# Edge attributes turned to feature rows in the plan's stage, and loaded by layer 0 as they are

### What does this kernel compute?

```python
def reference(x, src, dst, edge_attr_16, ...):
    h = relu(layernorm(x))
    # layer 0
    feats = concatenate([edge_attr_16, h[src], h[dst]], axis=-1)
    m = relu(feats @ msg_w1 + msg_b1)
    msgs = (m @ msg_w2 + msg_b2) @ msg_w3 + msg_b3
    g = relu(msgs @ ag_w1 + ag_b1)
    gate = ((g @ ag_w2 + ag_b2) @ ag_w3 + ag_b3)[:, 0]
    attn = softmax of gate over the edges of each receiver
    aggr = segment_sum(attn[:, None] * msgs, dst)
    x = x + update(concatenate([h, aggr], axis=-1))
    # layer 1: two attention convolutions without edge attributes
    x = x + layer1(relu(layernorm(x)))
    return x
```

### Which lines change?

The split now goes in ten blocks of 5000 consecutive edges, and makes each of the three parts once. TensorE turns the block in the planning stage, 125 edges at a time with 48 rows out of each turn; ScalarE copies eight turns at a time out of PSUM into `cols`, and three transfers write the copies of the parts, which makes `attr_dram` 96 rows by edges. TensorE's turns stand between its products for the plan: two blocks ahead of the first, two ahead of the second, six ahead of the last. In layer 0 the load of a step takes a block of 96 rows by 128 edges straight into `attr_t`; the turn on TensorE, the copy on ScalarE and the buffers for them are gone, and so are two pairs of lag in the engines' order. A slot of `attr_t` is now free for its next load when the products that read it are done.

```diff
--- before.py
+++ after.py
...
 STACK = PARTS * DE
-STACK_BLOCKS = 8
+STACK_BLOCKS = 10
+TURN = 8
 TOTAL_PAIRS = STEPS // 2
...
...
     with Stage(nc, "stack") as st2, Stage(nc, "plan") as st:
-        load_stack, stack_weights, stack_pool, stack_act = stack_attributes(nc, c, st2, attr)
+        load_stack, stack_weights, stack_pool, stack_act, stack_turn = stack_attributes(nc, c, st2, attr)
         ends = st.sb("ends", [P, KB * P], I32)
...
...
                 v.tensor_scalar(at[:], tile[0:1, :], float(width), None, ALU.mult)
-            v.tensor_scalar(c.chunk_at[:], chunk[0:1, :], float(P * STACK), None, ALU.mult)
+            v.tensor_scalar(c.chunk_at[:], chunk[0:1, :], float(P), None, ALU.mult)
             dve.wait_ge(s_slots, 1)
...
...
         def _(pe):
+            for n in range(2):
+                stack_turn(pe, n)
             pe.wait_ge(s_counted, TILES - 1)
             nc.tensor.matmul(ps_count[:], c.ones[:], count[:], start=True, stop=True).then_inc(s_total, 1)
+            for n in range(2, 4):
+                stack_turn(pe, n)
             pe.wait_ge(s_picked, KB)
...
...
                 last.then_inc(s_turned, 1)
+            for n in range(4, STACK_BLOCKS):
+                stack_turn(pe, n)
             pe.wait_ge(s_flag, 1)
...
...
         prod = st.sb("prod", [P, 2, 2, D])
-        attr = st.sb("attr", [P, PAIRS, 2, STACK], BF16)
         attr_t = st.sb("attr_t", [STACK, PAIRS, 2 * P], BF16)
...
         p_gate = [st.ps(f"gate{i}", [P, 4 * P]) for i in range(2)]
-        p_attr = st.ps("attr_ps", [STACK, 4 * P], BF16)
         s_got = [st.sem(f"got{k}") for k in range(PAIRS)]
...
         s_index, s_hot, s_dst, s_sum, s_clear = (st.sem(n) for n in ("index", "hot", "dst", "sum", "clear"))
-        s_aturn, s_attr_t, s_hturn, s_hid_t = (st.sem(n) for n in ("aturn", "attr_t", "hturn", "hid_t"))
+        s_hturn, s_hid_t = st.sem("hturn"), st.sem("hid_t")
         s_gmm, s_score = st.sem("gmm"), st.sem("score")
...
...
                 if messages and k % 2 == 0:
-                    sp_chunk[:] = load_four(nc, SP, c.chunk_at, 2 * q, CHUNKS * P * STACK)
+                    sp_chunk[:] = load_four(nc, SP, c.chunk_at, 2 * q, CHUNKS * P)
                 if k % 2 == 0:
...
                     if messages:
-                        need(sp, s_aturn, q - PAIRS + 2)
+                        need(sp, s_dst, q - PAIRS + 2)
                     half = it * (PAIRS // 2) + k // 2
...
                     for j in range(2):
-                        of = c.attr_dram[bass.ds(sp_chunk[k % 2 * 2 + j], P * STACK)]
-                        sp.dma_start(attr[:, k, j, :], of.rearrange("(p d) -> p d", p=P)).then_inc(s_attr[k], 16)
+                        sp.dma_start(attr_t[:, k, j * P:(j + 1) * P],
+                                     c.attr_dram[:, bass.ds(sp_chunk[k % 2 * 2 + j], P)]).then_inc(s_attr[k], 16)
...
...
-            def turn_attr(it, k):
-                q = it * PAIRS + k
-                pe.wait_ge(s_attr[k], 32 * it + 32)
-                need(pe, s_attr_t, q)
-                for j in range(2):
-                    last = nc.tensor.transpose(p_attr[:, j * P:(j + 1) * P], attr[:, k, j, :], c.ident_bf[:])
-                last.then_inc(s_aturn, 1)
-
             def pick(it, k):
...
...
                 if messages:
-                    pe.wait_ge(s_attr_t, q + 1)
+                    pe.wait_ge(s_attr[k], 32 * it + 32)
                 for j in range(2):
...
...
             if messages:
-                skewed(pe, [(4, gate_hidden), (3, turn_hidden), (2, pick), (0, turn_attr)], 4)
+                skewed(pe, [(2, gate_hidden), (1, turn_hidden), (0, pick)], 2)
             else:
...
             def _(act):
-                def keep_attr(it, k):
-                    q = it * PAIRS + k
-                    act.wait_ge(s_aturn, q + 1)
-                    need(act, s_dst, q - PAIRS + 1)
-                    nc.scalar.copy(attr_t[:, k, :], p_attr[:, 0:2 * P]).then_inc(s_attr_t, 1)
-
                 def relu_hidden(it, k):
...
...
-                skewed(act, [(3, relu_hidden), (3, lambda it, k: store(act, it, k)), (0, keep_attr)], 3)
+                skewed(act, [(0, relu_hidden), (0, lambda it, k: store(act, it, k))], 0)
...
...
     ROWS_IN = P - 3
-    EDGES = E // ROWS_IN // STACK_BLOCKS
+    EACH = E // STACK_BLOCKS
+    EDGES = EACH // ROWS_IN
+    TURNS = EDGES // TURN
+    BEHIND = (CHUNKS + 1) * P - E
     x = st.sb("x", [ROWS_IN, STACK_BLOCKS, EDGES, DE])
     rest = st.sb("rest", [ROWS_IN, 2, EDGES, DE])
-    parts = st.sb("parts", [ROWS_IN, 2, EDGES, STACK], BF16)
-    zeros = st.sb("zeros", [P, 2 * STACK], BF16)
+    parts = st.sb("parts", [ROWS_IN, 2, EDGES, 3, DE], BF16)
+    cols = st.sb("cols", [3 * DE, 2, EACH], BF16)
+    zeros = st.sb("zeros", [STACK, BEHIND], BF16)
     w_rest = st.sb("w_rest", [DE, HM])
     w_part = st.sb("w_part", [DE, 3, HM], BF16)
+    p_turn = [st.ps(f"turn{i}", [3 * DE, 8 * P], BF16) for i in range(2)]
     s_out = [st.sem(f"out{i}") for i in range(2)]
     s_x = [st.sem(f"x{n}") for n in range(STACK_BLOCKS)]
-    s_hi, s_rest, s_mid, s_low, s_copy, s_w, s_wout, s_zero, s_tail = (
-        st.sem(n) for n in ("hi", "rest_s", "mid", "low", "copy", "w", "wout", "zero", "tail"))
-    rows = c.attr_dram[0:E * STACK].rearrange("(p b e d) -> b p e d", b=STACK_BLOCKS, e=EDGES, d=STACK)
-    behind = (CHUNKS + 1) * P - E
-
-    def part(i, n):
-        return parts[:, i, :, n * DE:(n + 1) * DE]
+    s_hi, s_rest, s_mid, s_low, s_turn, s_cols, s_w, s_wout, s_zero, s_tail = (
+        st.sem(n) for n in ("hi", "rest_s", "mid", "low", "turn", "cols_s", "w", "wout", "zero", "tail"))
...
         for n in range(STACK_BLOCKS):
-            sp.dma_start(x[:, n, :, :], attr.rearrange("(p b e) d -> b p e d", b=STACK_BLOCKS, e=EDGES)[n]
+            sp.dma_start(x[:, n, :, :], attr.rearrange("(b p e) d -> b p e d", b=STACK_BLOCKS, e=EDGES)[n]
                          ).then_inc(s_x[n], 16)
...
...
             pool.wait_ge(s_hi, n + 1)
-            v.tensor_tensor(rest[:, i], x[:, n], part(i, 0), ALU.subtract).then_inc(s_rest, 1)
+            v.tensor_tensor(rest[:, i], x[:, n], parts[:, i, :, 0, :], ALU.subtract).then_inc(s_rest, 1)
             pool.wait_ge(s_mid, n + 1)
-            v.tensor_tensor(part(i, 5), rest[:, i], part(i, 3), ALU.subtract).then_inc(s_low, 1)
+            v.tensor_tensor(parts[:, i, :, 2, :], rest[:, i], parts[:, i, :, 1, :], ALU.subtract).then_inc(s_low, 1)
+
+    def turn(pe, n):
+        pe.wait_ge(s_low, n + 1)
+        for g in range(TURNS):
+            done = n * TURNS + g
+            need(pe, s_cols, done - 1)
+            for e in range(TURN):
+                last = nc.tensor.transpose(p_turn[done % 2][:, e * P:e * P + ROWS_IN],
+                                           parts[:, n % 2, g * TURN + e, :, :].rearrange("p a d -> p (a d)"),
+                                           c.ident_bf[0:ROWS_IN, 0:ROWS_IN])
+            last.then_inc(s_turn, 1)
...
         act.wait_ge(s_zero, 1)
-        half = behind * STACK // (2 * STACK)
-        act.dma_start(c.attr_dram[E * STACK:(E + behind) * STACK].rearrange("(p d) -> p d", d=2 * STACK),
-                      zeros[0:half, :]).then_inc(s_tail, 16)
-        for n in range(STACK_BLOCKS):
+        act.dma_start(c.attr_dram[:, E:E + BEHIND], zeros[:]).then_inc(s_tail, 16)
+
+        def split(n):
             i = n % 2
             act.wait_ge(s_x[n], 16)
-            need(act, s_out[i], 16 * (n // 2))
-            nc.scalar.copy(part(i, 0), x[:, n]).then_inc(s_hi, 1)
-            nc.scalar.copy(part(i, 1), x[:, n])
-            nc.scalar.copy(part(i, 2), x[:, n])
+            need(act, s_turn, (n - 1) * TURNS)
+            nc.scalar.copy(parts[:, i, :, 0, :], x[:, n]).then_inc(s_hi, 1)
             act.wait_ge(s_rest, n + 1)
-            nc.scalar.copy(part(i, 3), rest[:, i]).then_inc(s_mid, 1)
-            nc.scalar.copy(part(i, 4), rest[:, i]).then_inc(s_copy, 1)
-            act.wait_ge(s_copy, n + 1)
-            act.wait_ge(s_low, n + 1)
-            act.dma_start(rows[n], parts[:, i, :, :]).then_inc(s_out[i], 16)
+            nc.scalar.copy(parts[:, i, :, 1, :], rest[:, i]).then_inc(s_mid, 1)
+
+        def keep(n):
+            i = n % 2
+            need(act, s_out[i], 48 * (n // 2))
+            for g in range(TURNS):
+                done = n * TURNS + g
+                act.wait_ge(s_turn, done + 1)
+                nc.scalar.copy(cols[:, i, :].rearrange("d (p e) -> d e p", e=EDGES)[:, g * TURN:(g + 1) * TURN, :],
+                               p_turn[done % 2][:].rearrange("d (e p) -> d e p", p=P)[:, :, 0:ROWS_IN]
+                               ).then_inc(s_cols, 1)
+            act.wait_ge(s_cols, (n + 1) * TURNS)
+            row = 0
+            for part, copies in ((0, 3), (1, 2), (2, 1)):
+                to = c.attr_dram[row:row + copies * DE, n * EACH:(n + 1) * EACH].rearrange("(n d) e -> d n e", d=DE)
```

(17 more changed lines are left out.)

### Where does the old version spend its time?

How to read it: one execution, slowest core, us unless ns; L and a number is a source line. 1 busy time by engine, 2 the same in 40 slices (tenths; PEclk the granted TensorE clock), 3 DMA queues, 4 the chain that set the end, 5 groups by cost and what they waited for, 6 DMA issues and landing times. The chain is left out here.

```text
span 2404.3 us, 55569 instructions
## 1 busy us (share of the span) xinstructions
PE 1754.1 (73%) x11122; PEld 1420.1 (59%) x11123; DVE 1522.0 (63%) x4702; ACT 952.1 (40%) x2663; POOL 1281.1 (53%) x1385
## 2 busy tenths in 40 slices
PE   1106999999999599987756666677765676777773
PEld 1002888888888377766245555566633565666662
DVE  3715455555555699942657777777755777777675
ACT  0223333333333388833334334344433434334342
POOL 1321777777777000010177777777615777777770
PEclk9558999999999799999756787755566656555555
DMA  2222999999999388810155555555304444444441
GB/s 67 117 117 80 257 271 265 270 266 267 273 269 270 113 265 263 265 36 0 60 168 145 145 143 145 142 144 144 104 29 126 132 132 133 131 129 132 132 124 43
DMA packets 272133, 379.49 MB, mean 158 GB/s; under 512 B 101813, under 2 KB 171913, under 8 KB 270921
## 3 DMA queue, kind: packets, MB, share of 16 engines
q0 software_dynamic: 59904, 165.79, 25.7%
q1 hardware_dynamic: 180191, 146.56, 22.6%
q10 hardware_dynamic: 31929, 65.99, 7.3%
HBM read 287.34 MB, written 90.74 MB: 157 GB/s over the span
## 5 line engine op out<-in xcount | busy, mean ns | idle before, releaser
L1252 POOL DMA_INDIRECT edge_got<-gather_dram,edge_index x832 | 806.8, 970 | 290.8 <-issue 222.8
L1315 PE MATMUL edge_sum<-edge_got,edge_sum_hot 128*128 128x136 f32 (+1 forms) x1664 | 451.3, 420 | 245.5 <-DVE edge_got L1434 194.2
L1315 PEld LDWEIGHTS edge_sum<-edge_got,edge_sum_hot 128*128 128x128 f32 x1664 | 360.5, 298 | 288.8 <-issue 272.0
L1016 POOL DMA_INDIRECT score_got<-gather_dram,score_index x416 | 394.1, 947 | 170.6 <-issue 103.5
L1273 PE MATMUL edge_dst<-sums_table,edge_pick_hot 128*128 x2496 | 337.2, 291 | 81.9 <-DVE edge_prod L1376 61.6
L1273 PEld LDWEIGHTS edge_dst<-sums_table,edge_pick_hot 128*128 128x128 bf16 x2496 | 275.2, 133 | 133.0 <-issue 100.2
L1124 DVE TENSOR_TENSOR score_got<-score_dst,score_got 128x512 f32<-128x512 f32 x208 | 144.0, 692 | 261.7 <-PE score_dst L1049 249.0
L1376 DVE TENSOR_TENSOR edge_prod<-edge_dst,edge_got 128x512 f32<-128x512 f32 x208 | 143.6, 690 | 236.0 <-DMA edge_got<-gather_dram,edge_index 217.9
L1346 ACT ACTIVATE edge_away<-keep_node_row,keep_neg_local 128x128 f32<-128x128 f32 x832 | 265.1, 390 | 0.0
L1333 ACT ACTIVATE edge_weight_row<-edge_diff 128x128 f32<-128x128 f32 (+1 forms) x52 | 16.1, 309 | 581.1 <-DVE edge_diff L1423 581.1
L1075 PE MATMUL score_gate<-first_wg,score_hid_t 128*128 128x128 f32 x1664 | 236.9, 285 | 0.7 <-ACT score_hid_t L1097 0.7
(11 more groups left out here) (339 smaller groups left out, 2719.5 us busy)
## 6 DMA issues: line engine op xcount, KB each, us to landing
payload_dram<-score_got ACTq DMA_DIRECT2D x208, 257.0 KB
agg_pay<-payload_dram SPq DMA_DIRECT2D x208, 257.0 KB
edge_pick_hot<-hot_dram SPq DMA_DIRECT2D x208, 128.0 KB
score_local<-local_dram SPq DMA_DIRECT2D x104, 128.0 KB
hot_dram<-score_hot SPq DMA_DIRECT2D x104, 128.0 KB
edge_got<-gather_dram,edge_index POOLq DMA_INDIRECT x832
score_attr<-attr_dram SPq DMA_DIRECT2D x416, 24.0 KB
attr_dram<-stack_parts ACTq DMA_DIRECT2D x8, 1171.9 KB
```

What stands on the lines that cost most here:

```text
L1016: nc.gpsimd.indirect_dma_start(got[:, k, j, :], None, c.gather_dram[layer][:, :], bass.IndirectOffsetOnAxis(ap=index[:, k // 2, k % 2 * 2 ...
L1252: nc.gpsimd.indirect_dma_start(got[:, k, j, :], None, c.gather_dram[layer][:, :], bass.IndirectOffsetOnAxis(ap=index[:, k // 2 % 6, at:at ...
L1315: last = nc.tensor.matmul(p_sum[k % 4][:, j * F:(j + 1) * F], sum_hot[:, k // 2 % 4, at * P:(at + 1) * P], got[:, k, j, D:W], start=True, ...
```

### How fast was the old version?

| | before |
|---|---|
| median of 3 runs | 2402.76 us (2401.49 to 2410.77) |
| the profiled execution's own time | 2406.22 us |
| its span | 2404.3 us |
| mean granted TensorE clock | 0.759 of full speed |
| busy: PE, PEld, DVE, ACT, POOL | 1754.1, 1420.1, 1522.0, 952.1, 1281.1 us |
| DMA: packets, bytes, mean rate | 272133, 379.49 MB, 158 GB/s |

### Did it help?

The edit cost 7.5% of the run time.

| | before | after |
|---|---|---|
| median | 2402.12 us (2396.44 to 2410.77, 4 runs) | 2582.09 us (2577.97 to 2586.51, 4 runs) |
| ratio to before | | 1.0746, 95% interval 1.0707 to 1.0785 |
| span of the profiled execution | 2404.3 us | 2577.2 us |
| planning stage, from GpSimd's first instruction to that of the stage behind it | 64.9 to 189.4 us: 124.5 | 68.7 to 381.0 us: 312.3 |
| layer 0's edge pass, first to last gather | 235.7 to 780.5 us: 544.8 | 427.5 to 960.5 us: 533.0 |

A forecast was written before the change was run, and what follows sets the result against it. The prediction took GpSimd's gathers to bound layer 0 and SyncE's chain the planning stage's end. 2402.8 - 15 (turns) - 3 (lag) - 10 (planning stage) gave about 2375 us, between 2345 and 2405.

The forecast's parts named there:

- ScalarE's work in the planning stage: Planning stage: grows from 34 us of casts to about 67 us plus waits, ending near 165 us.
- the rate of the casts: Planning stage, ScalarE: 0.86 us for a cast of 800 columns, applied to 6280 columns in ten blocks.
- the sum: Whole kernel: 2402.8 - 15 - 3 - 10 = about 2375 us.
- SyncE's chain: Planning stage's end: stacked weights at 137.66, keys at 171.09 behind attribute traffic; fewer, longer descriptors bring them forward, 10 us gained.
- layer 0 would gain about 18 us: Layer 0: 15 us from removing TensorE's two turns a pair, 3 more for two pairs less of lag.
- 3 for less lag: Layer 0: two pairs less of lag gain 3 us.
- the full 48 us of TensorE's turns: Layer 0, upper bound: 208 pairs x 0.23 us of weight loads removed from TensorE = 48 us.
- the gathers' floor: Layer 0, GpSimd: gathers of 0.95 us plus 0.30 us issue keep a pair from going below 2.50 us.
- the strongest way to a slower kernel: Layer 0 loads 0.1 us a pair slower, planning stage 15 us longer: about 2438 us; chance of slower 0.12.
- slow short rows in layer 0: Layer 0 loads: 96 short rows 100 KB apart, slower per descriptor on full DMA engines, 0.1 us a pair.

### Why was the prediction wrong?

The main cause of the outcome is ScalarE's copy out of PSUM in the planning stage. It wrote single 2-byte elements 80 bytes apart, and took 4.79 us for 1000 elements of a partition; the same copy with its loops exchanged, so that it wrote runs of 8 elements, took 0.985 us. Fifty copies stood one behind the other, a new one every 4.35 us. That exchange alone took the kernel from 2582.1 to 2439.9 us, 142 of the 180 us lost. The Trainium skill, in "Advanced Engine Details and Errata" under "SBUF Cachelines", says that SBUF has lines of 16 bytes, that at least two accesses to a line are needed to hide its latency, and that another line at every access is penalised. The trace agrees with that rule: with a new line for each element a copy took 4.79 us, with eight elements to a line 0.985 us. No run tried runs shorter than eight, so how few elements of a line are enough is not shown.

The second cause is the three stores of each block on ScalarE's queue: one of them was issued in 3.8 us, during which ScalarE's next cast waited. With the copies quick, and one store in place of three, the time went from 2439.9 to 2393.3 us (the ratio to the kernel before, 0.9960, 0.9944 to 0.9975); that store lays the rows in an order that does not fit the stacked weights, so it shows what the time hangs on and is not a kernel to use. With the copies quick and the three stores merely in the opposite order, which gives the reference's result, one run took 2403.75 us, the time of the kernel before.

Point by point:

- That ScalarE's work in the planning stage would be about 67 us, 6280 columns in each of ten blocks at the rate of the casts, be done near 165 us, and leave 10 us of gain in the sum: wrong, and this is the step that failed. It applied the rate of a cast that writes runs of 16 elements (0.86 us for 800) to a copy that writes single elements 80 bytes apart. The copies alone took 217 us, the last stores went out at 370.65 us, and the stage lost 187.8 us. With a write of runs the rate did hold: 0.985 us for 1000, against 1.07 us by the rule of the casts.
- The sum has no term for issuing the stores. It took 4.7 us in each of ten blocks, and ScalarE's next cast began 4.8 us after the last copy.
- That the planning stage hung on SyncE's chain behind the attribute traffic, and that fewer, longer descriptors would bring it forward by 10 us: the first half was right. The stacked weights went at 102.6 us instead of 137.7, and with the copies quick and one store a block the planning masks were stored at 156.1 us instead of 180.7. But the gain did not reach the stage's end, because ScalarE's blocks then ended it: the stage took 121.6 us, where the unchanged stage took 124.5 us in one trace and 120.8 in another, so of the 10 us none is shown. In the change as it stands the stage took 312.3 us.
- That layer 0 would gain about 18 us (15, and 3 for less lag), bounded by the gathers of GpSimd and not the full 48 us of TensorE's turns: the sign was right, the size too large. With the planning stage left as it was and only layer 0 changed (it reads blocks of the same size that hold other values) the kernel took 2393.0 us, ratio 0.9949 (0.9932 to 0.9967), so 8 to 16 us. The gathers took 536 us from first to last instead of 545. A pair went on in 2.58 us (536.4 / 208) instead of 2.62, still over the 2.50 that the prediction took as the gathers' floor. That the gathers set this pace is not shown: in the changed kernel they and their issue fill 497 of 533 us, but in 100 us of layer 0 TensorE still shows 100 us busy and the DMA engines a share of 0.99, and no run took one of these away. Nor is the part of the lag measured by itself.
- That the strongest way to a slower kernel was slow short rows in layer 0 and a planning stage 15 us longer: the place was right for the second half, ScalarE in the planning stage, and the size was off by a factor of twelve. No harm from the short rows shows: 8 to 12 us were gained from first to last gather, with the DMA engines' share at 1.00 before and 0.99 after.

The account: +187.8 us in the planning stage, -11.8 us in the gathers of layer 0, and -3.1 us in all the rest, give the 172.9 us between the two spans. What is not settled is why the third store of a block took 3.8 us behind stores of 48 and 32 rows and, in at least five of ten blocks, 0.8 us behind stores of 16 and 32; and the kernel with the quick copies and the three stores was about 8 us slower than its stage and its layer 0 explain (2403.1 + 39.1 - 10.5 = 2431.7 us against 2439.9, its runs spanning 12.7 us).

### What carries over to other kernels?

Before a rate is carried from one copy to another, read the innermost step of what it reads and of what it writes: a step of 80 bytes between 2-byte writes made a copy 4.9 times as slow, and exchanging two loops gave all of it back. Work that is moved out of a loop is not cheaper for being done once; here a copy of 0.37 us a pair on ScalarE, hidden beside other engines, became 217 us in a row in a stage where nothing covered them. Stores issued by an engine that also computes are part of its time: look at the idle time in front of its next instruction.

### What did the hardware show that was not expected?

- A ScalarE copy of 48x1000 bfloat16 from PSUM to SBUF took 4.79 us with single elements written 80 bytes apart, and 0.985 us both with dense writes and with runs of 8 elements every 80 bytes. In the last, the reads from PSUM stepped by 256 bytes at each element, at no cost.
- Three stores of 48, 32 and 16 rows of 10,000 bytes were issued in 0.36, 0.44 and 3.84 us; the same in the order 16, 32, 48 in 0.33, 0.44 and 0.80 us in one block, and in 1.6 to 3.9 us together over ten blocks; one of 96 rows, the same bytes, in 0.34 us.
- TensorE's busy share in layer 0 stayed at 100 of 100 us while its instructions fell from 857 to 800 and the pace rose by 2%: the share alone did not show that TensorE could run fewer instructions and not go faster in proportion.
